# Two gated layers on one core: the second layer's norm by sequence inside the mixing turns, first scores in the last turn, gathered rows added beside the path transposes

### What is the reference?

```python
# layer 0, end: paths mixed per token and head, normed, projected
o = p_ctx[..., 0:1] * fir_s + p_ctx[..., 1:2] * fir_l + p_ctx[..., 2:3] * delta_out + p_val[..., None] * v
s = _rmsnorm(o, norm_w).reshape(b, l, H * DV) @ W_o
x = x + s * _silu(out + shared)          # out: two experts' rows per token, gathered and added
# layer 1
xn = _layernorm(x, axis=-1)
attn = softmax((xn @ Wq.T + bq) @ (xn @ Wk.T + bk).T / sqrt(d))      # within a sequence
attn = eye + attn;  attn = attn - mean(attn, -1)
s = attn @ xn
q = batchnorm(xn) @ w_q.T;  sim = q . keys                            # statistics over all tokens
sc, indices = top 8 of the sums of two top-8 lists, per head
hmid = sigmoid(sc) * gelu(xn . down[indices])
x = x + s * silu(hmid @ up[indices])
```

### What was edited?

Layer 1's norm goes from a stage of its own into the turns: turn b takes the mean and variance of sequence b-2, normalizes, transposes and sums sequence b-3, copies sequence b-4 back, with the normalized rows written straight to their final place. The last sequence's norm and the batch statistics go into the first attention tiles, so that these are unrolled for two sequences. The hidden products of sequence 0, its projections and the product of queries and keys go into turn 8, and the first two scores into turn 9. Gathered rows are added two tiles' pairs a turn, ahead of the weighing. Layer 1's weights are loaded once ten of the sixteen additions are done, and TensorE's turns are unrolled.

```diff
-        xsum = RK[:, 7168:8192].rearrange("p (b d) -> p b d", b=NB)
+        xsum = RT[:, :].rearrange("p (b d) -> p b d", b=NB)
+        mv = [lntmp[:, 2, k * 2 * TPB:(k + 1) * 2 * TPB].rearrange("p (q m) -> p q m", q=TPB) for k in range(2)]
...
+        def normed_turn(pe, c, bk):
+            pe.wait_ge(S("x2_ready"), c + 1)
+            if c > 0:
+                pe.wait_ge(S("x2_copied"), c)
+            for q in range(TPB):
+                mm = pe.transpose(pb[bk][:, q * P:(q + 1) * P], xn2[:, c * TPB + q, :], ident)
+            for q in range(TPB):
+                mm = pe.matmul(pb[bk + 1][:, 0:D], ones, xn2[:, c * TPB + q, :], start=(q == 0), stop=(q == TPB - 1))
+            mm.then_inc(S("x2_turned"), 1)
+        def normed_back(act, c, bk):
+            act.wait_ge(S("x2_turned"), c + 1)
+            act.activation(xT[:, seq(c)], pb[bk][:, :], ACT.Copy)
+            act.activation(xsum[:, c, :], pb[bk + 1][:, 0:D], ACT.Copy, scale=-1.0 / L).then_inc(S("x2_copied"), 1)
+        def normed_root(act, c):
+            act.wait_ge(S("ln2_var"), c + 1)
+            act.activation(rstd[:, c * TPB:(c + 1) * TPB], mv[c % 2][:, :, 1], ACT.Sqrt, bias=eps5).then_inc(S("ln2_std"), 1)
...
-            for b in range(NB):
-                r = b % 2
-                pe.wait_ge(S("x2_ready"), b + 1)
-                pe.wait_ge(S("x2_copied"), b + 1)
-                for q in range(TPB):
...
+                    if static(b, 1, 0) == q:
+                        pe.wait_ge(S("x2_copied"), NB)
                     project(b + 1)
+                if static(b, 0, 1) == q:
+                    pe.wait_ge(S("x1_done"), NB + 1)
                 if where != "first":
                     values(*preceding(b, q, r)[0:2])
+                if static(b, 0, 2) == q:
+                    normed_turn(pe, NB - 1, 0)
...
-            project(0)
-            scores(0, 0, 0)
-            scores(0, 1, 0)
-            over_tiles(pe, tile)
+            over_attention(pe, tile)
...
-            act.wait_ge(S("ln2_var"), 1)
-            act.activation(rstd[:, :], lntmp[:, 1, :], ACT.Sqrt, bias=eps5).then_inc(S("ln2_std"), 1)
-            act.wait_ge(S("wk_mm"), 1)
-            act.activation(WK, pb[5][:, :], ACT.Copy)
...
+                if static(b, 0, 1) == q:
+                    normed_root(act, NB - 1)
+                if static(b, 0, 3) == q:
+                    normed_back(act, NB - 1, 0)
+                if static(b, 1, 1) == q:
+                    act.wait_ge(S("bn_var"), 1)
+                    act.activation(bnc[:, 2:3], bnc[:, 1:2], ACT.Sqrt, bias=eps5).then_inc(S("bn_std"), 1)
...
+            def normed_in(c):
+                dve.wait_ge(S("ln2_std"), c + 1)
+                scale = rstd[:, c * TPB:(c + 1) * TPB]
+                dve.reciprocal(scale, scale).then_inc(S("ln2_done"), 1)
+                dve.wait_ge(S("ln2_done"), c + 1)
+                for q in range(TPB):
+                    t = c * TPB + q
+                    op = dve.tensor_scalar(xn2[:, t, :], acc[:, t, :], mv[c % 2][:, q, 0:1], rstd[:, t:t + 1],
+                                           ALU.subtract, ALU.mult)
+                op.then_inc(S("x2_ready"), 1)
+            def feature_sums(c):
+                dve.wait_ge(S("x2_copied"), c + 1)
+                dve.bn_stats(bnst[:, c * 6:(c + 1) * 6], xT[:, seq(c)]).then_inc(S("bn_v"), 1)
...
-                dve.wait_ge(S("x2_copied"), b + 1)
-                for q in range(TPB):
-                    op = normed(dve, x2st[:, r, q, :], acc, b * TPB + q)
...
                                          atmp[q % 2], ALU.mult, ALU.add).then_inc(S("at_o"), 1)
+                if static(b, 0, 0) == q:
+                    feature_sums(NB - 2)
+                if static(b, 0, 1) == q:
+                    normed_in(NB - 1)
+                if static(b, 1, 0) == q:
+                    feature_sums(NB - 1)
+                    dve.wait_ge(S("bn_v"), NB)
+                    dve.bn_aggr(bnc[:, 0:2], bnst).then_inc(S("bn_var"), 1)
+                if static(b, 1, 2) == q:
+                    dve.wait_ge(S("bn_std"), 1)
+                    dve.reciprocal(bnc[:, 2:3], bnc[:, 2:3]).then_inc(S("bn_v"), 1)
+                    dve.wait_ge(S("bn_v"), NB + 1)
+                    dve.tensor_tensor(bnc[:, 2:3], bnc[:, 2:3], col("gamma"), ALU.mult).then_inc(S("bn_v"), 1)
+                    dve.wait_ge(S("bn_v"), NB + 2)
+                    dve.tensor_tensor(bnc[:, 3:4], bnc[:, 2:3], bnc[:, 0:1], ALU.mult).then_inc(S("bn_v"), 1)
+                    dve.wait_ge(S("bn_v"), NB + 3)
+                    dve.tensor_tensor(bnc[:, 3:4], col("bbeta"), bnc[:, 3:4], ALU.subtract).then_inc(S("bn_v"), 1)
                 if static(b, NB - 1, 1) == q:
                     picks(0, 0)
...
                 sp.dma_start(xr, x_d[bass.ds(b, 1)].squeeze(0)).then_inc(S("ld_xr"), 16)
-            with sp.Fori(0, NB - 1) as b:
+            for b in range(NB):
+                if b == NB - 2:
+                    sp.wait_ge(S("mixed"), 40)
+                    for dst, src in ((aWq, a["aWq"]), (aWk, a["aWk"]), (down, a["down"]),
+                                     (wqk, a["wqk"].rearrange("p s h d -> p (s h) d")),
+                                     (keys, a["keys"].rearrange("p s h k -> p (s h) k")),
+                                     (up, a["up"].rearrange("(e p) d -> p e d", p=P))):
+                        sp.dma_start(dst, src).then_inc(S("ld2"), 16)
                 residual_in(b)
-            sp.wait_ge(S("mixed"), 4 * NCH)
-            for dst, src in ((wqk, a["wqk"].rearrange("p s h d -> p (s h) d")),
-                             (keys, a["keys"].rearrange("p s h k -> p (s h) k")),
-                             (aWq, a["aWq"]), (aWk, a["aWk"]),
-                             (down, a["down"]), (up, a["up"].rearrange("(e p) d -> p e d", p=P))):
-                sp.dma_start(dst, src).then_inc(S("ld2"), 16)
-            residual_in(NB - 1)
             sync_layer1(sp)
...
                                    start=True, stop=True)
                 mm.then_inc(S("wk_mm"), 1)
+            hidden_of, project, scores = tensor_ahead(pe)
+            pe.sem_inc(S("at_s"), CREDIT)
+            pe.sem_inc(S("pr_mm"), CREDIT)
             def body(b, r, gate, paths_on, out_on, _):
                 if gate:
                     fuse_hidden(b, 0)
+                if b == NB:
+                    pe.wait_ge(S("ld2"), 96)
+                    pe.wait_ge(S("fh_ready"), 2 * NB + CREDIT)
+                    hidden_of(0, (0, 1))
                 if out_on:
                     mean_square(b - 2)
                 if gate:
                     fuse_hidden(b, 1)
+                if b == NB:
+                    hidden_of(0, (2, 3, 4))
+                    keyed_queries()
                 if paths_on:
                     path_weights(b - 1, 1 - r)
                 if gate:
                     fuse_logits(b, r)
+                if b == NB + 1:
+                    scores(0, 0, 0)
+                    scores(0, 1, 0)
                 if out_on:
                     project_out(b - 2)
-                if isinstance(b, int) and b == NB:
-                    keyed_queries()
-            over_stages(pe, body)
+                if b >= 3:
+                    pe.wait_ge(S("fz_mul"), 4 * min(b - 1, NB - 1) + 4)
+                    normed_turn(pe, b - 3, 4)
+                if b == NB:
+                    hidden_of(0, (5, 6, 7))
+                    pe.wait_ge(S("a_ready"), EB + 2)
+                    project(0)
+            over_stages(pe, body, flat=True)
             tensor_layer1(pe)
...
                     squares(b - 2, r)
+                if b >= 4:
+                    normed_back(act, b - 4, 4)
+                if b == NB:
+                    hidden_in(0, 0, (0, 1, 2, 3, 4))
                 if gate:
                     fuse_gelu(b, r, 0)
+                if b >= 3:
+                    normed_root(act, b - 3)
                 if out_on:
                     root(b - 2)
                 if paths_on:
                     path_spread(b - 1, 1 - r)
                 if gate:
                     fuse_gelu(b, r, 1)
+                if b == NB:
+                    act.wait_ge(S("wk_mm"), 1)
+                    act.wait_ge(S("mixed"), 4 * NCH)
+                    act.activation(WK, pb[2][:, :], ACT.Copy)
                 if b % 2 == 0 and 2 <= b <= NB:
                     gate_pair(b // 2 - 1)
+                if b == NB:
+                    hidden_in(0, 0, (5, 6, 7))
+                    act.wait_ge(S("bq_ready"), 1)
+                    act.wait_ge(S("fz_mul"), 4 * NB + 1)
+                    projected(0, 0)
+            hidden_in, projected = scalar_ahead(act)
+            act.sem_inc(S("at_p"), CREDIT)
+            act.sem_inc(S("qk_ready"), 1)
+            act.sem_inc(S("a_ready"), 2)
             over_stages(act, body, flat=True)
+            normed_back(act, NB - 2, 4)
             scalar_layer1(act)
         @block.vector
...
```

(126 more changed lines are left out.)

### Where does the old version spend its time?

One profiled execution on the slowest core, in us unless ns is written; L12 is line 12 of the kernel. 1 busy time (PEld: TensorE's weight loads), 2 busy tenths in 40 slices (PEclk: granted clock), 3 DMA queues, 4 the chain that ended last, 5 costly groups with the idle time before them and its releaser, 6 DMA issues.

```text
span 1359.6 us, 21651 instructions
## 1 busy us (share of the span) xinstructions
PE 1120.6 (82%) x6730; PEld 883.0 (65%) x6730; DVE 1096.2 (81%) x2288; ACT 855.6 (63%) x1259; POOL 726.7 (53%) x470
## 2 busy tenths in 40 slices
PE   3979999777999999788668887878788878887776
PEld 1446667666999998455455566666666656666675
DVE  5186774999699999777754457999999989999998
ACT  2579993443444444555536456878788877878785
POOL 0046886001000000766510007999999999999997
PEclk9979996889999999988859998999999999989988
DMA  8003447557655551111210000000000000000002
GB/s 270 4 24 63 88 91 163 163 158 223 144 137 129 119 137 33 41 43 41 62 62 1 0 0 1 1 1 1 2 0 0 0 1 0 0 0 1 0 1 63
DMA packets 176387, 77.20 MB, mean 57 GB/s; under 512 B 111389, under 2 KB 166566, under 8 KB 175910
## 3 DMA queue, kind: packets, MB, share of 16 engines
q1 hardware_dynamic: 171802, 65.39, 19.0%
q0 software_dynamic: 4496, 10.76, 2.7%
HBM read 49.04 MB, written 27.07 MB: 56 GB/s over the span
## 4 chain that ended last, share of the span: by engine, by line
PE 40%; DVE 32%; ACT 11%; issue 9%; DMA 3%; SPq 3%; POOL 2%; DVEq 1%; ACTq 0%; POOLq 0%
DVE RF L1892 9%; DVE RW L811 8%; PE bank L574 7%; ACT bank L691 5%; PE bank L561 3%; DMA RH<-xs_d 2%; PE bank L1303 2%; PE bank L479 2%; PE bank L1130 2%; DVE RP L782 2%; PE bank L506 2%; PE bank L1204 2%; DVE RP L779 2%; ACT L691 2%; PE bank L1320 2%
## 5 line engine op out<-in xcount | busy, mean ns | idle before, releaser
L453 POOL TENSOR_TENSOR RW<-RW 128x1024 f32<-128x1024 f32 x256 | 494.0, 1968 | 156.9 <-ACT RW L652 129.9
L811 DVE SCALAR_TENSOR_TENSOR RW<-RW,RP,bank 128x1024 f32<-128x1024 f32 x256 | 313.5, 1278 | 27.8 <-ACT bank L691 25.7
L691 ACT ACTIVATE bank<-RW 128x1024 f32<-128x1024 f32 x256 | 259.7, 1025 | 45.8 <-DVE RW L811 39.8
L574 PEld LDWEIGHTS bank<-con,RW 128*128 128x128 f32 x2048 | 235.9, 145 | 76.0 <-DVE RW L811 37.8
L574 PE MATMUL bank<-con,RW 128*128 128x128 f32 x2048 | 266.4, 281 | 22.7 <-DVE RW L811 17.5
L1020 POOL DMA_INDIRECT RK<-ys_d,slot x64 | 70.2, 1098 | 234.9 <-DMA ys_d<-RH 210.6
L1892 DVE SCALAR_TENSOR_TENSOR RF<-RV,small,RF 128x512 f32<-128x512 f32 x208 | 156.1, 751 | 6.3
L561 PE MATMUL bank<-RK 128*128 128x128 f32 x512 | 84.3, 332 | 84.7 <-DVE RK L801 84.7
L561 PEld LDWEIGHTS bank<-RK 128*128 128x128 f32 x512 | 77.4, 239 | 108.7 <-issue 81.6
L1501 ACT ACTIVATE RH<-bank,eb 128x256 f32<-128x256 f32 x156 | 63.6, 472 | 38.2 <-PE bank L1194 26.3
L1204 PE MATMUL bank<-RW,RH 128*128 128x128 f32 x624 | 78.7, 280 | 3.2 <-ACT RH L1501 2.5
(11 more groups left out here) (269 smaller groups left out, 2166.1 us busy)
## 6 DMA issues: line engine op xcount, KB each, us to landing
RW<-in_w SPq DMA_DIRECT2D x78, 256.0 KB, 3.1
xs_d<-RS SPq DMA_DIRECT2D x1, 4992.0 KB, 17.1
RH<-xs_d SPq DMA_DIRECT2D x39, 128.0 KB, 3.1
ys_d<-RH SPq DMA_DIRECT2D x39, 128.0 KB, 3.0
klv_d<-RA SPq DMA_DIRECT2D x8, 512.0 KB
RH<-klv_d SPq DMA_DIRECT2D x16, 256.0 KB, 3.5
RA<-in_x SPq DMA_DIRECT2D x4, 512.0 KB, 6.0
klv_d<-RT SPq DMA_DIRECT2D x8, 256.0 KB
```

The costliest lines, as they stand in the source:

```text
L453: pool.tensor_tensor(Z[:, h].rearrange("p (i j) -> p i j", i=NK), sim[:, q % 2, h, 0, :].unsqueeze(2).to_broadcast([P, NK, NK]), sim[:, q ...
L574: mm = pe.matmul(pb[2 + e // 4][:, (e % 4) * P:(e % 4 + 1) * P], Z[:, h, e * P:(e + 1) * P], ident, start=(h == 0 and e % 4 == 0), stop=(h ...
L691: act.activation(SG[:, h % RING, :], Z[:, h, :], ACT.Sigmoid).then_inc(S("sg_done"), 1)
L811: dve.scalar_tensor_tensor(Z[:, h, :], Z[:, h, :], t8[:, q % 2, h, 7:8], SG[:, h % RING, :], ALU.is_ge, ALU.mult).then_inc(S("mk_done"), 1)
```

### How long did it take before?

| | |
|---|---|
| median of 3 runs | 1363.55 us (1362.08 to 1363.67) |
| profiled execution, its own time / span | 1361.48 us / 1359.6 us |

### What was predicted before the run?

The prediction saw no full engine in the mixing turns, a loop of waits, then everything waiting for the norm. 31.8 - 5 - 3 gave about 24 us off, taken as 23: 1341 us, range 1332 to 1352.

### Faster or slower?

The kernel now needs 1.1% less time.

The changed kernel took 1347.18 us (median of 4 runs, 1346.21 to 1351.38), against 1362.82 us of the kernel before in runs beside it. The ratio is 0.9892, 95% interval 0.9874 to 0.9909: 15.6 us faster, with 23 forecast. The profiled execution took 1346.21 us, of which the span is 1344.4 us.

A forecast was written before the change was run, and what follows sets the result against it.

The forecast's parts named there:

- The 31.8 us between last statistics and first softmax can go: Norm stage between mixing and attention: its 31.8 us, from 701.8 to 733.60 us, are what the change can remove.
- The turns stay even, rows out of the line against norm in: Mixing turns: about 4.3 us per pair leaves the line, about 4 us comes in; even within 6 us over the stage.
- the 6 us allowed: Mixing turns: the margin within which the forecast called them even over the stage.
- the premise that no engine is full in the turns: Mixing turns: a loop of waits, VectorE to ScalarE to TensorE and back, with no engine full.
- The last two turns grow by about 5 us: Last two mixing turns: hidden products, eight GELUs and first scores lengthen them by about 5 us.
- The last sequence's norm costs the attention about 3 us: First attention tiles: the one sequence's norm left for them costs about 3 us.
- The product-key layer stays as it was: Product-key layer: not stated in the prediction, whose sum has no term for it.
- The strongest rival: Mixing turns: all TensorE-bound, seven grow by 4 us each, ending near 1369 us; chance 0.04 of slower by over 0.2%.

### Why was the prediction right in its direction and too high in its gain?

The main cause, outright: most of the 32.1 us that the norm's own stage lost was paid back where its pieces went, above all in the attention's first tiles (14.5 us); and the two parts of the change, the norm and the gathered rows, both live off the same wait in a turn and do not add. With the gathered rows moved into VectorE's wait for the path transposes and the norm left in its stage, the kernel took 1340.83 us against 1361.51, 20.7 us off. With the norm moved into the turns and the rows left at the turn's end, it took 1350.28 us against 1363.42, 13.1 us off. Both together are 15.6 us off, not 33.8. The wait was one hole of 2.1 to 3.8 us a turn: the rows remove it, and the norm without the rows leaves 0.2 to 1.9 us of it in all but the first turns. With the rows in it, a turn is 14.6 us; the norm then lies on the loop, and a turn is 17.2 us. From first to seventh weighing the norm costs 2.7 us where the rows are elsewhere (109.8 against 107.1) and 12.8 us where they fill the wait (100.5 against 87.7). The busy times over these six turns say why: VectorE is busy 79.9 of 107.1 us in the kernel before and 80.0 of 87.7 with the rows moved, so it was idle time that went. The norm adds about 10 us of VectorE's work. With the rows elsewhere it goes into the idle time (89.6 busy of 109.8); with the rows in the wait it lengthens the turns (90.5 of 100.5). Read on top of the rows' move, stage by stage in the traces, the norm's move saves 31.3 us of its stage and costs 12.8 us in these turns, 9.2 in the last two and 14.5 in the attention's first nine tiles.

- *The 31.8 us between last statistics and first softmax can go.* Right: from last residual to first softmax 33.4 us became 1.3, 32.1 less.
- *The turns stay even, rows out of the line against norm in.* 6.6 us were gained up to the seventh weighing, just past the 6 us allowed. Both terms were there, one was short. The norm was put at about 4 us a pair and cost 12.8 us over three pairs, with the rows in the wait. The rows were sized by their own duration, 4.3 us a pair; moved alone they gave 19.4 us over three pairs, and 37.06 - 29.24 = 7.8 us in the longest. What was wrong is the premise that no engine is full in the turns. For a stretch of that pair TensorE was busy 20.38 of 20.40 us: it had waited 4.97 us, behind the rows' additions on VectorE, and then ran its sixteen path transposes in 3.67 us at a granted clock of 0.50, against 1.98 us at 1.00. With the rows moved, the six turns ran at 1.00, against 0.87, and the loop, followed step by step, did not pass through TensorE.
- *The last two turns grow by about 5 us.* They grew by 5.0, 40.8 against 35.8 from seventh weighing to last residual, but the number is in part luck. The rows' move alone shortens this stretch by 4.2 us, to 31.6, and the work added to these turns costs 9.2 on top of that; with the rows put back it costs 3.6 (39.4).
- *The last sequence's norm costs the attention about 3 us.* This is the step that failed: first to tenth softmax grew by 14.5 us, 30.1 to 44.6. The 3 us were stated without a row. With the pieces left out of the attention's first tiles the stretch was 33.4 us, so they cost 11.2; the other 3.3 stay open. The attention passes each tile from VectorE to ScalarE to TensorE and back, each engine in its own order, so that a piece which waits in one engine's order holds up all. With the roots replaced by copies, and so four table loads of 1.28 us gone, the stretch lost 4.8 us; with only the batch root moved two tiles later, where its statistics are ready, it lost 4.5 us and the kernel took 1340.83 us. The Trainium skill, in "ScalarE: Activation LUTs", section "What ACT_TABLE_LOAD costs", puts a switch at about 1283 ns for the load and 1380 ns for a drain. This trace agrees on the load, 1.28 us; no drain of that size is seen at it, as an activation of 0.60 us from 708.73 is followed by the load at 709.35 and that by the root at 710.65.
- *The product-key layer stays as it was.* Not said, but in the sum: it grew by 3.7 us. It grew in every variant, by 1.1 to 4.8 us. Its candidate sums on VectorE, 32 of them, took 48.2 us before and 54.1 us after, but 55.3 us where the layer grew by only 1.1, so their length alone does not account for it. The cause stays open.

That the time still came near the forecast is in part luck: 6.6 us gained in the turns, where nothing was forecast, stand against 11.5 us too little for the attention and 3.7 us for the product-key layer, where nothing was put.

The strongest rival, turns bound by TensorE that grow by 4 us each, did not come about: a steady turn of the changed kernel is 17.2 us, against 17.9 for the mean turn before (107.1 / 6), and the chain through it has VectorE, ScalarE and GpSimd, no matmul. On top of the rows' move the norm does lengthen a turn, by 2.6 us from 14.6, but not through TensorE.

What stays open is whether the norm's move gains or loses anything on top of the rows' move. The traces say 786.0 us with both against 782.6 with the rows alone from the first weighing on, the medians 1347.18 against 1340.83, but the two intervals of the ratio, 0.9874 to 0.9909 and 0.9803 to 0.9888, meet. A gain worth the 32 us of the norm stage it surely is not.

### What carries over to other kernels?

An idle stretch inside a loop can be spent once: when a change puts two things beside the same wait, size them together, and read what the second one costs from the loop with the first one in it. A stage taken off the end is worth its length less what its pieces do to the loops that receive them, and in a loop handed from engine to engine that is not their busy time: a function-table switch, or a wait for a result made in the tile just before, can hold up all engines; here either cost over 4 us. Put such a result's user some tiles behind its maker.

### What did the runs show of the hardware?

TensorE's clock was part of the price of a stalled loop. In the kernel before, TensorE waited 4.97 us for the input of its path transposes, and the sixteen of them took 3.67 us at a granted clock of 0.50, the lower level of 1.2 GHz; eighteen us later the same sixteen, with TensorE busy all through, took 1.98 us at 1.00, which is 2.4 GHz. Moving 4.27 us of VectorE work out of every second turn cut that wait to 0.96 us, and TensorE ran at 1.00 over six turns, in each turn read busy 12.9 of 14.62 us; for the longest pair of turns 7.8 us were saved. That the shorter wait kept the clock up is what the two traces suggest; no run changed the one without the other.

The product-key layer adds candidate scores on VectorE, one shape 32 times. These rows over the whole span (duration in ns: shortest, median, longest) are, of the kernel before,

```profile
L782 DVE TENSOR_TENSOR RP<-RP x32: 691/1290/2416, 832.0 to 1333.7; 128x512 f32<-128x512 f32 x32
```

and of the changed kernel:

```profile
L807 DVE TENSOR_TENSOR RP<-RP x32: 761/1734/2424, 813.1 to 1317.8; 128x512 f32<-128x512 f32 x32
```

One instruction of one shape takes 0.69 to 2.4 us, while GpSimd's additions, 1.97 us each, run beside it. The Trainium skill, in "SBUF — State Buffer", section "SBUF: two separate sides", says that a VectorE instruction with two inputs in SBUF and a GpSimd instruction that reads SBUF exclude each other for a whole instruction. The spread fits that: in the kernel before the longest is 2416 - 691 ns, or 1.73 us, over the shortest, less than one GpSimd addition. No run here separates the two engines to show it.
